# Two-layer transformer with routed experts: order of the second chunk's gathers and of the results' stores

**Profile.** The page is one execution under the profiler, slowest core; times in us unless marked ns, Lnnn a source line. Parts: engine busy times, 40 slices in busy tenths (PEclk is TensorE's granted clock), DMA queues, the critical chain, the costliest instruction groups (busy, mean ns, idle before and its releaser), DMA issues.

```text
span 673.5 us, 17746 instructions
## 1 busy us (share of the span) xinstructions
PE 648.4 (96%) x5406; PEld 546.9 (81%) x5406; DVE 476.2 (71%) x2139; ACT 534.1 (79%) x1776; POOL 365.3 (54%) x678
## 2 busy tenths in 40 slices
PE   6999999999999999999998999999999999999997
PEld 5778888878888888779896788888888888777996
DVE  4866767777786767887755767687768776887743
ACT  3987888788897878675775989898989898976654
POOL 4654545575546654635653545465755575562655
PEclk9999999999999999999999999999999999999999
DMA  9999999998000000034321000000000000031140
GB/s 270 274 314 309 266 273 315 312 306 221 1 1 18 17 1 1 33 97 155 113 70 55 2 2 1 3 1 9 17 10 2 10 25 3 12 98 37 39 134 11
DMA packets 67469, 64.65 MB, mean 96 GB/s; under 512 B 7794, under 2 KB 63999, under 8 KB 67121
## 3 DMA queue, kind: packets, MB, share of 16 engines
q1 hardware_dynamic: 62624, 56.41, 29.6%
q0 software_dynamic: 3136, 6.34, 2.8%
q10 hardware_dynamic: 1616, 0.79, 0.5%
HBM read 19.93 MB, written 44.75 MB: 96 GB/s over the span
## 4 chain that ended last, share of the span: by engine, by line
PE 81%; DVE 8%; issue 4%; ACT 3%; DMA 2%; POOL 1%; SPq 1%; DVEq 0%; POOLq 0%; ACTq 0%
PE ps L459 16%; PE ps L568 14%; PE ps L605 14%; PE ps L454 10%; PE ps L456 8%; PE ps L455 8%; PE ps L722 5%; PE ps L708 4%; DVE ring L1197 2%; ACT ring L900 2%; PE ps L642 1%; DMA wkn<-in_w_qkv 1%; DMA f_xs<-xs_scratch 1%; DMA xs_scratch<-row,posi 1%; PE ps L660 1%
## 5 line engine op out<-in xcount | busy, mean ns | idle before, releaser
L345 POOL TENSOR_SCALAR ring<-ring,rs 128x256 f32<-128x256 f32 (+1 forms) x500 | 219.6, 458 | 216.2 <-DVE rs L1208 215.7
L900 ACT ACTIVATE ring<-ring,mn 128x256 f32<-128x256 f32 (+1 forms) x512 | 243.3, 488 | 0.0
L459 PE MATMUL ps<-ident,ring 128*128 128x128 f32 x896 | 121.4, 275 | 4.3 <-POOL ring L345 2.1
L568 PE MATMUL ps<-qk 64*128 64x256 f32 (+1 forms) x1024 | 115.2, 363 | 0.8 <-DVE mn L1197 0.6
L605 PE MATMUL ps<-pt,v 128*64 128x256 f32 (+1 forms) x1024 | 111.9, 359 | 1.4 <-DVE pt L1224 0.6
L459 PEld LDWEIGHTS ps<-ident,ring 128*128 128x128 f32 x896 | 102.0, 142 | 11.3 <-POOL ring L345 3.6
L900 ACT ACTIVATION_READ_ACCUMULATOR ring<-ring,mn 128x1 f32 x512 | 103.9, 203 | 0.0
L605 PEld LDWEIGHTS ps<-pt,v 128*64 128x64 f32 x1024 | 65.6, 136 | 45.8 <-issue 14.8
L568 PEld LDWEIGHTS ps<-qk 64*128 64x128 f32 x1024 | 82.6, 187 | 18.8 <-issue 10.0
L868 ACT COPY qk<-ps 128x512 f32<-128x512 f32 x128 | 74.9, 585 | 25.0 <-PE ps L456 23.8
L1197 DVE CUSTOM_DVE_ANT_0 ring<-ps,cm 128x128 f32<-128x128 f32 (+1 forms) x256 | 73.6, 350 | 4.3 <-PE ps L568 4.3
(11 more groups left out here) (211 smaller groups left out, 1342.7 us busy)
## 6 DMA issues: line engine op xcount, KB each, us to landing
xs_scratch<-padt SPq DMA_DIRECT2D x16, 2064.0 KB, 21.5
f_xs<-xs_scratch SPq DMA_DIRECT2D x50, 129.0 KB, 2.4
w<-in_W SPq DMA_DIRECT2D x16, 256.0 KB, 6.0
xs_scratch<-padt SPq DMA_DIRECT2D x2, 1677.0 KB, 20.9
T<-in_bias SPq DMA_DIRECT2D x2, 512.0 KB, 7.9
T<-in_bias SPq DMA_DIRECT2D x1, 1024.0 KB, 10.5
bu<-in_w_kv_up SPq DMA_DIRECT2D x1, 1024.0 KB, 7.9
row<-in_x SPq DMA_DIRECT2D x1, 768.0 KB, 12.6
```

The lines of the kernel that those rows point to most:

```text
L345: i = pool.tensor_scalar(ring[:, hh, it, 0:w], ring[:, hh, it, 0:w], rs[:, q], 1.0, ALU.mult, ALU.mult)
L459: return pe.transpose(out, src, ident[:, :])
L568: i = pe.matmul(PS[u % 2][hh][:, 256 * it:256 * it + w], qk[rows, 128 * it:128 * it + 128], qk[rows, 256:256 + w], start=True, stop=True)
L900: i = act.activation(ring[:, hh, it, 0:w], ring[:, hh, it, 0:w], ACT.Exp, bias=mn[:, q], scale=-1.0, accum_out=sm[:, q])
```

**Old kernel.**

| | before |
|---|---|
| median of 3 runs | 675.27 us (673.52 to 675.5) |
| profiled execution, its own time | 674.87 us |
| its span in the profile | 673.5 us |
| TensorE (PE) busy | 648.4 us, 96% of the span |
| ScalarE (ACT) busy | 534.1 us, 79% |
| VectorE (DVE) busy | 476.2 us, 71% |
| GpSimd (POOL) busy | 365.3 us, 54% |
| chain that ended last | PE 81%, DVE 8%, issue 4%, ACT 3%, DMA 2%, POOL 1% |
| granted TensorE clock, mean | 0.999 |

**Task.**

```python
x = x + attn_a(layernorm(x), w_qkv, w_out, rel_bias)      # softmax(q k / 8 + bias) v
x = x + ffn(layernorm(x), Wr, br, ln_g, ln_b, W1, b1, W2, b2)
x = x + attn_b(layernorm(x), w_kv_down, w_kv_up, w_q, w_out)
x = x + ffn(layernorm(x), Wr, br, ln_g, ln_b, W1, b1, W2, b2)

def ffn(x, ...):
    router_probs = softmax(x @ Wr + br)
    gates, idx = max(router_probs), argmax(router_probs)
    xn = layernorm(x) * ln_g + ln_b
    h = relu(xn @ W1[idx] + b1[idx])
    return (h @ W2[idx] + b2[idx]) * gates
```

**Modification.** The numbers of a tile's tokens are copied out of `f_xs` into a new tile `f_tok`, so that a place of `f_xs` is free once VectorE is done with it, and the gather waits for that and no longer for the store. The results get 11 places in place of 8. GpSimd waits, ahead of the store of tile 6 (`HOLD` is 6), until tiles 12 to 23 are gathered. The index of the last five tiles is made in steps 75 and 76, after it was made in step 78. `Y(10)` moves ahead of the transposes of tile 12 and `Y(11)` ahead of `H(12)`. The transposes and the products of tile 0 move behind the values' products of their step, and some of ScalarE's exponentials, VectorE's copies and weighings change places around steps 61 to 67.

```diff
-NY = 8
+NY = 11
+HOLD = LAST_POST["place"] - F0 - 1
-INDEX = {59: 0, 60: 1, 61: 2, 63: 3, 65: 4}
-INDEX_LATE = 78
+INDEX = {60: 1, 63: 3, 65: 4}
+INDEX_TR = {60: 0, 63: 2}
+INDEX_LATE = {75: 5, 76: 6}
+    f_tok = sb("f_tok", [128, 2, NF], U32)
 # GpSimd
         def back(n):
+            if n == HOLD:
+                for g in range(GROUP_OF[F_EACH], GROUP_OF[NF - 1]):
+                    pool.wait_ge(d_xs[g], 16 * (GROUPS[g][1] - GROUPS[g][0]) * (st + 1))
             pool.wait_ge(v_fy, NF * st + n + 1)
             pool.indirect_dma_start(
-                ys_dram[st], bass.IndirectOffsetOnAxis(ap=f_xs[:, n % NX, 128:129].bitcast(U32), axis=0),
+                ys_dram[st], bass.IndirectOffsetOnAxis(ap=f_tok[:, st, n:n + 1], axis=0),
 # TensorE
             if n in AT_ONCE:
+                if n == F_EACH:
+                    Y(n - 2)
                 XT(GROUP_OF[n])
-                Y(n - 2)
+                if n == F_EACH:
+                    Y(n - 1)
...
-            if 0 <= n < NF:
+            if 0 < n < NF:
                 H(n)
...
             if s % 2 and 5 <= s < NU + 4:
                 PV(s - 5)
                 PV(s - 4)
+            if n == 0:
+                XT(0)
             if s in LAST and s < max(LAST):
                 out_last(*LAST[s])
+            if n == 0:
+                H(0)
 # ScalarE
-            if NU < s < NU + 2:
-                expo(s - 2)
...
-            if 2 <= s <= NU:
+            if 2 <= s < NU + 2:
                 expo(s - 2, (0, 1) if s % 2 or s == NU else (0,))
+            if n == 0:
+                XT(0)
 # VectorE
+            if part == 6:          # the second half of the former part 5
...
+            if n in FIRST_OF:      # in Y(n)
+                a0, a1 = GROUPS[FIRST_OF[n]]
+                dve.tensor_copy(f_tok[:, st, a0:a1].rearrange("p (n a) -> p n a", a=1),
+                                f_xs[:, a0 % NX:a0 % NX + a1 - a0, 128:129].bitcast(U32))
...
+            if s == NU:
+                TR(s - 4)
...
-            if s == INDEX_LATE:
-                index(5)
+            if s in INDEX_LATE:
+                index(INDEX_LATE[s])
 # SyncE
                 if n >= NX:
-                    sp.wait_ge(d_ys[(n - NX) % NY], 16 * (st * len(range((n - NX) % NY, NF, NY)) + (n - NX) // NY + 1))
+                    sp.wait_ge(v_fy, NF * st + n - NX + 1)
```

More of the change, by code:

```diff
@@ L791, in step @@
                 Y(n - 2)
-            for g in range(NG):
-                if n == max(GROUPS[g][0] - 2, -1) and GROUPS[g][0] not in AT_ONCE:
+            for g in range(1, NG):
+                if n == GROUPS[g][0] - 2 and GROUPS[g][0] not in AT_ONCE:
                     XT(g)
@@ L1368, in next_weights @@
         def next_weights(n):
-            if n == 12:
+            if n == 13:
                 low(wqkl[:, 0:1024], bq[:, :], wqkh[:, 0:1024], a_m, 5, v_m, scale=-0.125)
@@ L1375, in next_weights @@
                 low(wvl[:, :], bu[:, 1024:2048], wvh[:, :], a_wv, 3, v_wv)
-            if n == 11:
+            if n == 12:
                 low(wo[:, :, 128:256], bo[:, :, :], wo[:, :, 0:128], a_wo, 3, v_wo)
@@ L1414, in step @@
                 post_a(b)
-            if 4 <= s < NU + 4:
+            if 4 <= s < NU + 4 and s != NU:
                 TR(s - 4)
+            if s in INDEX_TR:
+                index(INDEX_TR[s])
+            if s == NU + 3:
+                routes(s - 1)
             if s == NU + 1:
@@ L1434, in step @@
                     pre_a(b)
+                if s == NU - 3:
+                    weigh(s - 2)
                 S(s)
-            if s % 2 and 3 <= s < NU:
+            if s % 2 and 3 <= s < NU and s != NU - 3:
                 weigh(s - 2)
@@ L1445, in step @@
                 out_last()
-            if s > NU:
+            if s > NU and s != NU + 2:
                 routes(s)
```

**Effect.** The kernel now needs 0.72% more time.

| | before | after |
|---|---|---|
| median of 10 executions each | 675.26 us | 680.09 us |
| lowest to highest | 672.96 to 677.91 us | 678.65 to 681.4 us |
| ratio, 95% interval | 1 | 1.0072 (1.0056 to 1.0088) |
| profiled execution, its own time | 674.87 us | 681.96 us |
| its span in the profile | 673.5 us | 680.6 us |

The changed kernel is slower by 0.72%, or 4.8 us. Lines of the page of after: busy time of the engines, TensorE's granted clock in 40 slices, and shares of the chain that ended last.

What follows compares the result with a forecast made beforehand. TensorE, busy 96% of the span, was taken to set the time with its few gaps. The terms +2.1 - 0.4 - 0.4 - 0.3 summed to +1.0 us, or 676.3 us, in a range of 672.4 to 678.9 us.

Steps and rivals of the forecast that it cites:

- The second stage starts some 2.1 us later: GpSimd's held stores, resuming near 335.3 us, delay the results' load and next layer norm, so the second stage starts 2.1 us later.
- The slack between load and power: Between the load of the results and the next layer norm's power, roughly 0.9 us of the delay was taken as slack.
- Only some 0.3 us is won: At the kernel's end, held stores need until about 671 us against a last store start of 671.32, winning some 0.3 us.
- The gain at tile 12: Y(10) fills most of TensorE's 1.26 us gather wait: 0.5 us kept in the first stage (swallowed), 0.3 us in the second.
- The gain at tile 0: Tile 0's copy, 0.47 us on the chain, moves behind the exponentials and gives about 0.4 us in each stage.
- The rival for a slower end: Tile 23 delayed and stores at 1.35 us pitch: second stage 4 to 5 us late, 679 us; any slower outcome 0.33.

**Why the prediction was wrong.**

It said 676.3 us, no change that counts, in a range up to 678.9 us; the kernel takes 680.09 us. Three terms of the sum failed: how late the second stage starts, what TensorE's clock does then, and what the held stores cost at the end.

- **The main cause of the measured outcome** is GpSimd's wait in the first stage (the hold), ahead of tile 6's store, until tiles 12 to 23 are gathered. Without this wait in either stage, and all else of the change in place, the kernel took 674.59 us. With the wait in the first stage only it took 679.23 us; in the second only, 675.5 us; with both it is 680.09 us. The two add up to the 5.5 us over 674.59 us: 4.6 + 0.9, where the 0.9 is within the noise. Its path was foreseen: the hold moves all later stores, tile 19's store releases the load of the results, and that load releases the second stage's first layer norm. TensorE, busy 96% of the time, then has nothing to do for 3.72 us.
- **The account of the two traces**, whose last stores lie 7.01 us apart: the second stage's first transpose is 3.44 us late, 2.34 us more are lost by its first scores, 0.59 us is won from there to the last product, and 1.82 us are lost between that and the last store. The medians differ by 4.8 us only, since the profiled execution of the changed kernel took 1.9 us more than its median. So the parts must be smaller in the median, and no run shows by how much each.
- **"The second stage starts some 2.1 us later": mis-sized, 3.44 us.** The prediction had the held stores resume at 335.3 us, when tile 23 lands. Tile 23 did land at about 335.4, but the store started 0.9 us behind that, at 336.26: the time from a landing to the start of the store had no term. The first store took 1.38 us where 0.98 was counted, and the thirteen steps from tile 6's store to tile 19's took 1.32 us on average, not 1.28. (Thirteen steps of 1.28 us from 335.3 give 351.9, not the 352.3 of the prediction, so its own sum hid 0.4 us of the miss.) Tile 19's store started at 353.48, the load at 355.96, not 354.7, and GpSimd's power for the next layer norm at 359.29, not 358. The slack between load and power, taken as 0.9 us, was right: 0.84.
- **What the sum left out: the clock.** It had no term for what TensorE does after a gap. The granted clock was 0.70 in the 4 us of the gap and 0.50 and 0.52 in the two stretches of 4 us behind it; the first scores came 5.78 us late where the first transpose was 3.44 us late. With 30 idle transposes in the gap the clock stayed at 1.00 there and those 2.3 us were gone from the trace, but only 0.8 us from the median, with overlapping intervals. The mean clock of whole executions points the same way: its median is 0.992 for the changed kernel and 0.991 with the wait in the first stage only, against 0.997 before, 0.9965 with no wait and 0.9945 with the wait in the second stage only. With the gap filled, the three executions of ten that kept 0.999 took 677.17 to 678.4 us, and the seven whose clock fell somewhere 678.73 to 681.9 us. All this points to the clock as a part of the loss; how much of the 4.8 us is not settled; an estimate is the 1.2 us left when the 3.44 us of late start are taken from the 4.6 us of the first stage's wait.
- **"Only some 0.3 us is won" at the end: wrong in sign.** The prediction had the last held store start at about 671 us where the last store had started at 671.32. With the wait in the second stage only, tile 6's store started at 648.46 and the last one at 671.78, nineteen stores in a row at 1.30 us each on average. How far the last store lies behind the start of the last product shows the cost: 4.48 us in the changed kernel and 2.66 us before, 4.63 us with the wait in the second stage only and 2.72 us with no wait. That is 1.8 to 1.9 us in the traces, and 0.9 us in the medians, where the intervals overlap.
- **The gain at tile 12** was of the order predicted in the trace: TensorE waited 0.87 + 0.57 us around the transposes of tiles 12 to 15 where it had waited 1.26 + 0.21 us, and had done one more product by then. Its last product of the first stage starts 0.44 us earlier than before. As the prediction said, this is lost as soon as GpSimd sets the start of the second stage.
- **The gain at tile 0 and all other reorderings** (predicted 0.4 us in each stage for tile 0) cannot be told from nothing: all of the change but GpSimd's wait gives a ratio of 0.9987 (0.9969 to 1.0005), which is 0.6 us at best estimate, for tile 12, tile 0, the earlier index and the 11 places together. Tile 0's gain in the first stage could reach the second only by earlier gathers of the second chunk. They began at 326.33 us where they had begun at 326.40, and between 323.79 and 326.40 in the traces of the four variants, so one trace does not show a gain of this size. TensorE's waits at the end of the first stage's attention moved to other places (a new one of 0.88 us for `ol`) rather than vanish.
- **The rival for a slower end** (tile 23 late or stores at a wider pitch, 4 to 5 us at the second stage's start, 679 us) came nearest in time, but mostly not by its own reasons: tile 23 landed when it was counted to, the stores came 1.32 us apart on average, most of them 1.28, and the start was 3.44 us late. The rest of the time came from the clock and from the end.

The waits on GpSimd bought next to nothing. They were to keep the stores' traffic away from the gathers. TensorE waited for rows of `f_xs` for 2.7 us in both stages of the kernel before and 1.1 us in the changed one, but 1.2 us in the changed kernel without the waits, so nearly all of this gain comes from the rest of the change. The longest of these transfers took 4.5, 3.2 and 3.8 us to land in the three.

**What to carry to other kernels.**

An engine with half its time idle may still have its idle time in the wrong place. GpSimd here had pauses enough to absorb a hold, but the hold pushed back 14 stores, the last of them the one that another stage waits for, and they drained at 1.28 us or more each; before holding a queue, count what stands between the hold and the next stage's first input, and place the hold only where nothing waits behind it. A wait of the bottleneck engine can cost more than its length, since its clock may drop behind it: from the first transpose to the first scores of the second stage it took 8.39 us behind the gap of 3.72 us, and 6.05 us before.

**What the runs showed of the hardware.**

- TensorE's granted clock fell to 0.50 to 0.57 behind gaps in TensorE's work, where other traces kept 1.00. It did so behind the gap of 3.72 us, and in the run without the hold with gaps of 1.09 and 0.64 us, where the kernel before with 1.08 and 0.66 us stayed at 1.00. With the hold in the second stage only, which is the same kernel up to there, gaps of 1.08 and 0.68 us left it at 1.00. The same sequence of work is so at full clock in one execution and not in the next.
- The same happened in a second place. Near the end of the second stage's attention, behind gaps of about 1.03 and 0.46 us, the clock was 0.67 in after (612 to 616 us), 0.66 without a hold (604 to 608 us) and 0.71 with the hold in the first stage only (612 to 616 us); with the hold in the second stage only, and with 30 idle transposes in the gap of 3.72 us, it stayed at 1.00 behind gaps of 1.02 and 0.46 us. In before the longer of these gaps was 0.59 us and the clock 1.00. Whether the new order makes the fall more frequent is not shown.
- The end of a store's span on GpSimd is not the end of its transfer. Tile 19's store ends at 354.46 in after and the load that waits for it starts at 355.96, 1.50 us later. The Trainium skill, page "Perfetto Trace Analysis", section "DMA Instruction — SWDGE (GPSIMD)", says that this span ends when the last descriptor is written and not when the data have moved; the trace agrees.
- Fourteen indirect stores in a row, tiles 6 to 19, kept a pitch of 1.28 to 1.31 us with two exceptions (1.68 and 1.37 us); their number in the queue did not slow them.
